# Seven calls of a software-pipelined loop body in other places: a six-layer local transformer on eight cores

## What was changed

It moves seven calls and changes nothing in any of them. TensorE: the second projection goes behind the transposes of the probabilities, ffn_out ahead of the fourth projection, the sixth projection ahead of out_project. The cyclic order of the fills of p_x stays what it was. VectorE: shares goes ahead of result, rotate 2 ahead of norms 0. ScalarE: ffn_affine goes behind exponentials, so that it stands just before the load of the Gelu table.

```diff
--- before.py
+++ after.py
@@ -2741,9 +2741,10 @@
                 def body(step):
                     if there(step + 2):
                         project(step + 2, 0)
-                        project(step + 2, 1)
                     if there(step):
                         turn_probs(step)
+                    if there(step + 2):
+                        project(step + 2, 1)
                     if there(step + 1):
                         turn_keys(step + 1)
                     if there(step + 2):
@@ -2752,10 +2753,10 @@
                         turn_queries(step + 1)
                     if there(step):
                         mix(step)
+                    if there(step - 2):
+                        ffn_out(step - 2)
                     if there(step + 2):
                         project(step + 2, 3)
-                    if there(step - 2):
-                        ffn_out(step - 2)
                     if there(step + 1):
                         scores(step + 1)
                     if there(step + 3):
@@ -2766,10 +2767,10 @@
                         project(step + 2, 4)
                     if there(step - 1):
                         ffn_turn(step - 1)
+                    if there(step + 2):
+                        project(step + 2, 5)
                     if there(step):
                         out_project(step)
-                    if there(step + 2):
-                        project(step + 2, 5)
                     if there(step - 1):
                         ffn_hidden(step - 1)
 
@@ -2912,10 +2913,10 @@
                         centre(step)
                     if there(step + 1):
                         scale_keys(step + 1)
+                    if there(step):
+                        shares(step)
                     if there(step - 1):
                         result(step - 1)
-                    if there(step):
-                        shares(step)
                     if there(step + 3):
                         edge(step + 3)
                     if there(step + 2):
@@ -2927,8 +2928,8 @@
                     if there(step - 1):
                         ffn_moments(step - 1)
                     if there(step + 2):
+                        rotate(step + 2, 2)
                         norms(step + 2, 0)
-                        rotate(step + 2, 2)
                     if there(step):
                         normalise(step)
                     if there(step - 2):
@@ -3062,11 +3063,10 @@
                         keep_mixed(step)
                     if there(step + 2):
                         values(step + 2, 4)
-                    if there(step - 1):
-                        ffn_affine(step - 1)
                     if there(step + 1):
                         exponentials(step + 1)
                     if there(step - 1):
+                        ffn_affine(step - 1)
                         act.preload_act_table(ACT.Gelu)
                     if there(step + 2):
                         values(step + 2, 5)
```

## The program it belongs to

```python
def l2norm(t):
    return t / jnp.maximum(jnp.linalg.norm(t, axis=-1, keepdims=True), 1e-12)
def attn_layer(x, Wqkv, qs, ksc, Wo):
    q, k, v = jnp.split(x @ Wqkv, 3, -1)
    q, k, v = (sh(q), sh(k), sh(v))
    q = l2norm(q) * qs
    k = l2norm(k) * ksc
    ...
    q = q * cos * scale + rotate_half(q) * sin * scale
    k = k * cos * inv + rotate_half(k) * sin * inv
    out = local_attention(q, k, v)
    out = out.transpose(0, 2, 1, 3).reshape(b, n, INNER)
    return out @ Wo
def ffn_layer(x, g, bln, W1, b1, W2, b2):
    mu = x.mean(-1, keepdims=True)
    var = ((x - mu) ** 2).mean(-1, keepdims=True)
    xn = (x - mu) / jnp.sqrt(var + 1e-05) * g + bln
    a, gate = jnp.split(xn @ W1 + b1, 2, -1)
    return a * jax.nn.gelu(gate, approximate=False) @ W2 + b2
for i in range(DEPTH):
    x = attn_layer(shift_tokens(x), Wqkv[i], q_scale[i], k_scale[i], Wo[i]) + x
    x = ffn_layer(shift_tokens(x), ln_g[i], ln_b[i], W1[i], b1[i], W2[i], b2[i]) + x
```

## The kernel as it stood

| what | before |
|---|---|
| median of three runs | 1417.79 us |
| the profiled execution, its own time | 1417.92 us |
| span of its slowest core (spans of the eight: 1402.4 to 1416.1) | 1416.1 us |
| TensorE matmul busy | 1187.0 us (84%) |
| TensorE weight load busy | 817.4 us (58%) |
| VectorE busy | 974.5 us (69%) |
| ScalarE busy | 785.6 us (55%) |
| GpSimd busy | 505.5 us (36%) |
| granted TensorE clock, all cores | 0.914 to 0.934 |

### Its profile

One profiled execution on the slowest core, in us unless ns is written; L12 is line 12 of the kernel. 1 busy time (PEld: TensorE's weight loads), 2 busy tenths in 40 slices (PEclk: granted clock), 3 DMA queues, 4 the chain that ended last, 5 costly groups with the idle time before them and its releaser, 6 DMA issues. The chain is left out here.

```text
span 1416.1 us, 39130 instructions; the slowest of 8 cores (1402.4 to 1416.1 us)
## 1 busy us (share of the span) xinstructions
PE 1187.0 (84%) x15647; PEld 817.4 (58%) x15647; DVE 974.5 (69%) x2047; ACT 785.6 (55%) x1297; POOL 505.5 (36%) x420
## 2 busy tenths in 40 slices
PE   5999999994849998888575789889888899789984
PEld 3566666663526775566343456656666666566663
DVE  2888888884357426666344778878888878878862
ACT  2788888883314333355322456667666666567662
POOL 0000000002100004000104787677776877767740
PEclk7899999997768999799677899999999999999996
DMA  5400000001300000000200223333333333333220
GB/s 166 115 19 19 20 19 19 20 12 44 92 3 1 1 0 1 1 3 3 89 14 1 64 79 92 88 80 88 84 98 81 84 93 82 98 78 83 55 65 12
DMA packets 70805, 73.17 MB, mean 52 GB/s; under 512 B 25867, under 2 KB 44577, under 8 KB 70370
## 3 DMA queue, kind: packets, MB, share of 16 engines
q1 hardware_dynamic: 70626, 70.68, 19.1%
HBM read 34.39 MB, written 2.95 MB: 26 GB/s over the span
## 5 line engine op out<-in xcount | busy, mean ns | idle before, releaser
L3092 POOL TENSOR_TENSOR loc_rot<-loc_rot,loc_part 128x512 f32<-128x512 f32 x120 | 153.6, 1281 | 149.2 <-DVE loc_part L2804 148.2
L2623 PE MATMUL loc_p_w<-local_wqkv,loc_sT 128*128 128x512 f32 x360 | 194.1, 631 | 6.7 <-DVE loc_part L2804 3.0
L634 DVE CUSTOM_DVE_ANT_0 att_biased<-att_p_s,time_bias 128x1024 f32<-128x1024 f32 x128 | 156.3, 1222 | 43.5 <-ACT att_probs L684 28.3
L3100 POOL TENSOR_TENSOR loc_rnorm<-loc_floor,minus_half 128x16 f32<-128x16 f32 x60 | 173.5, 2904 | 0.2
L684 ACT ACTIVATE att_probs<-att_biased,att_least 128x1024 f32<-128x1024 f32 x128 | 147.5, 1152 | 46.9 <-DVE att_least L634 43.0
L575 PE MATMUL att_p_t<-ident,att_probs 128*128 128x128 f32 x1024 | 142.5, 277 | 6.8 <-DVE att_pT L642 5.5
L575 PEld LDWEIGHTS att_p_t<-ident,att_probs 128*128 128x128 f32 x1024 | 118.2, 142 | 43.2 <-issue 15.8
L2802 DVE TENSOR_TENSOR loc_rot<-loc_p_w,local_table 128x512 f32<-128x512 f32 x120 | 82.3, 686 | 87.9 <-ACT loc_square L2963 79.1
L2963 ACT ACTIVATE loc_square<-loc_p_w 128x512 f32<-128x512 f32 x120 | 69.3, 607 | 83.8 <-PE loc_p_w L2623 83.6
L721 POOL COPY att_v<-v_all 128x64 f32<-128x64 f32 x16 | 3.8, 237 | 271.9 <-PE att_p_o L587 271.9
L642 DVE COPY att_pT<-att_p_t 128x512 f32<-128x512 f32 x128 | 87.8, 686 | 2.9 <-PE att_p_t L575 2.9
(11 more groups left out here) (426 smaller groups left out, 2545.7 us busy)
## 6 DMA issues: line engine op xcount, KB each, us to landing
loc_vw<-loc_v SPq DMA_DIRECT2D x478, 64.0 KB, 2.0
local_wqkv<-in_L_ffn_Wqkv SPq DMA_DIRECT2D x36, 256.0 KB, 3.7
local_wo<-in_L_ffn_Wo SPq DMA_DIRECT2D x6, 512.0 KB, 4.8
q_pair<-q_terms SPq DMA_DIRECT2D x48, 48.0 KB
k_pair<-k_terms SPq DMA_DIRECT2D x48, 48.0 KB
local_w<-in_L_ffn_W1p SPq DMA_DIRECT2D x6, 384.0 KB, 3.0
prj_xT<-in_L_attn_xT SPq DMA_DIRECT2D x2, 1024.0 KB, 9.2
expert_w<-in_L_ffn_w SPq DMA_DIRECT2D x1, 2048.0 KB, 11.2
```

Source lines behind the costliest of these rows:

```text
L634: dve.tensor_tensor_reduce(biased[:, t % 2, :], p_s[t % 2][:], g.time_bias[:, TB - 1 - t:TB - 1 - t + SEQ], 1.0, -NEG, ALU.add, ALU.min, l ...
L2623: pe.matmul(p_w[n % 2][:], sT[:, step % 2, 0:P], ly.wqkv[:, side(step), m * CH:(m + 1) * CH], start=True, stop=True)\
L3092: pool.tensor_tensor(rot[:, m], rot[:, m], part[:, m], ALU.add).then_inc(s_add, 1)
L3100: pool.tensor_tensor(rnorm[:, half], floor_[:, half], g.minus_half[:, 0:LOCAL_HEADS], ALU.pow).then_inc(s_pow, 1)
```

## Timing with the edit

New time over old: 0.9954, so close to no change.

The changed kernel took 1411.36 us (median of 20 runs) where the kernel before took 1418.03 (median of 20 as well). The ratio is 0.9954, with a 95% interval of 0.994 to 0.9967, so it is faster by 6.5 us of 1418, about 0.46%. In some executions the cores of a die show a lower granted clock and the time is longer; all ratios leave these out, so that the one with the second projection moved alone rests on three executions and the one with two moves undone on four.

What follows compares the result with a forecast made beforehand. The prediction took TensorE, busy 90.27 of 100 us, to bound the loop. From 12 us won at the key transposes it took some 3 us, net 9 to 10 us, giving 1408 us, between 1396 and 1423.

Steps and rivals of the forecast that it cites:

- TensorE sets the pace: In the loop: TensorE's matmuls are busy 90.27 of 100 us, VectorE 82.03, ScalarE 65.73, so TensorE's idle tenth counts.
- The gap at the key transposes is worth 12 us: At the key transposes: the second projection fills the wait for ScalarE's copy, 0.4 us a step, 12 us over 30 steps.
- Some of it goes back into the wait for GpSimd's scaled queries: At TensorE's 6.7 us wait in 4 of 20 steps: time won earlier partly returns there, within some 3 us off.
- The other moves take little by themselves: The moves besides the second projection's: each takes out little alone; no separate size was given.
- strongest way to the slower side: At ffn_hidden: ffn_affine, waiting for both exponentials, stalls TensorE some 0.5 us in 30 steps; without the keys' gain, 1433 us.
- the sixth projection ahead of out_project hides it: Around out_project: the sixth projection covers VectorE's later result, now behind the 1.21 us reduction of shares.
- ffn_out first lets x be updated sooner: At the next layer's shift: x is updated sooner, but the fourth projection comes later; no size was given.
- The holes in mix will not shrink: In mix: the holes without a shown cause, 14.8 us, stay; counted among reasons to take off some 3 us.
- The sum: Whole kernel: 12 us at the keys less some 3 us, net about 9 to 10 us, under one per cent.
- a gain of over 0.5%: Whole kernel: the outcome of being faster by over 0.5%, given a chance of 0.58.
- what had 0.27: Whole kernel: the outcome of a time within 0.5% of the kernel before, given a chance of 0.27.

## Review

### Why the prediction was right in its direction and its range, and what its sum missed

**The main cause.** The kernel gained 6.5 us because the second projection now fills the gap in which TensorE waited for ScalarE's copy of the transposed probabilities. That wait fell from 11.4 to 0.4 us for a core (mean of eight). With this move alone the kernel took 0.9908 of the time before (0.9873 to 0.9942), some 13 us less; without it the other six moves took 1.0023 (1.0007 to 1.0039). So this one move earns about twice what the change brought, and the other six give half of it back. The granted clock doesn't explain it: in the loop it was 0.973 with this move alone, and 0.979 to 0.985 in the three kernels without it, all of them slower.

**TensorE sets the pace** (the prediction's first step, from its busy time of 90 in 100 us): right as far as the one move shows, since filling a wait of TensorE shortened the kernel by about the wait's length. But the other engines are close behind: the waits for ScalarE's xn and GpSimd's queries grew as soon as TensorE came earlier or they came later.

**The gap at the key transposes is worth 12 us** (second step): right in mechanism and size, 11 us by the wait and 13 by the kernel with this move alone.

**Some of it goes back into the wait for GpSimd's scaled queries, as part of 3 us taken off**: right. That wait rose from 9.1 to 12.4 us, and to 11.9 with the second projection moved alone.

**The other moves take little by themselves** (the step that failed): they gave back some 6 us between them, and two of them did what the sum did not have.

The first is the affine of the feed-forward part (ffn_affine), put behind the exponentials. TensorE now waits 10.4 us a core for its output xn ahead of ffn_hidden, up to 0.7 us a body. The prediction had this as its strongest way to the slower side, at 0.5 us a step, and gave it no place in the sum. Its own rows gave less: the affine, which ended at 100.52 us before, would end near 102.0 where TensorE took its first weights at 101.87, some 0.13 us a step. What they left out is that the second exponential, come forward, has to wait for VectorE's difference, 0.61 us in the body shown, and the affine waits with it. The wait was there, and yet it cost no time, for the reason under the holes below.

The second is result, the addition to x on VectorE, put behind shares. The prediction said that the sixth projection ahead of out_project hides it. Putting result back ahead took off 5.5 us in a kernel with the affine early (0.9962 to 0.9923) and 4.3 us in one with it late (0.9954 to 0.9924, within the noise: 0.9884 to 0.9964). It acts at two places. The next transposes of the probabilities need its bank read out: from the first projection to them took 27.9 us in 26 bodies with result late and the affine early, 22.4 with both early, and 22.5 with both late, where the wait for xn covers it. And the load of the next layer's scales is issued behind the copy of x that needs result, so GpSimd's wait for the scales rose from 0.6 to 6.4 us, once a layer, and the scaled queries that TensorE waits for came later: the way from the third projection to the query transposes is 3 us longer in each pair of kernels. The sixth projection was not moved alone, so whether it hides anything is not shown.

**ffn_out first lets x be updated sooner** (said in one clause): no sign of it. The shift transposes waited 4.7 us for x before and 6.7 us after (mean of six cores).

**The holes in mix will not shrink**: wrong too, and to the other side. Mix is the product of probabilities and values, and its holes are waits of TensorE that no semaphore explains. They fell from 20.3 to 10.8 us. It is the affine's move that does it: in the four kernels that have the affine behind the exponentials the holes are 10.8, 11.8, 12.7 and 13.4 us, in the four that have it ahead 19.2, 19.6, 20.2 and 20.3, whatever stands elsewhere. So the late affine costs 10 us at one place and frees 7 to 9 at another. In all three pairs of kernels that differ by it alone it is close to nothing: moved alone 0.9982 in place of 1 (0.9967 to 0.9998), in the seven 0.9954 in place of 0.9962, and with result ahead 0.9924 in place of 0.9923.

**The sum.** Forecast was a gain of 9 to 10 us, measured are 6.5. The largest term was right; of those that were missing, 10 us lost and 7 to 9 won by the affine's move nearly cancel, which was luck, and the late result took some 4 to 5 more. The prediction came near for that reason, not because the other six moves were neutral. It gave the best chance, 0.58, to a gain of over 0.5%; measured is 0.46%, with an interval of 0.33 to 0.6, so on this line the case falls, if narrowly, in what had 0.27.

**What stays open.** The kernel with five moves, the affine's and result's undone (0.9923), and the one with a single move (0.9908) can't be told apart within their intervals, so whether ffn_out, the sixth projection and rotate 2 in their new places cost anything is not settled. Nor is, by the ratios alone, what result costs with the affine late. There the best evidence is a pair with the affine late and the second projection unmoved: with the affine's move only 0.9982 (0.9967 to 0.9998), with four more moves, result's among them, 1.0023 (1.0007 to 1.0039). That the scales are what makes the queries late was not tried by issuing their load earlier.

### What to carry to other kernels

A call moved into a wait of the busiest engine is worth about that wait, and can be forecast from one row. Before calls of another engine change places, compare each one's end with the moment at which the busiest engine takes its result, and count the waits that the calls ahead of it will meet in their new places: the affine had 1.35 us to spare, and stands now behind 1.15 us of exponentials and a wait of 0.61 us. A late update also reaches as far as the transfers queued behind the one that needs it. And with two suspects, all four kernels are needed: with the affine undone, the kernel did not gain, and one may think that result only took over; but undoing both gained no more than undoing result.

### What the runs showed of the hardware that was not expected

The holes in mix are not random. The page's "issue" is a wait that no semaphore explains; in this view of a body of the kernel with the second projection alone, mix has 128 matmuls and stands still ahead of the last two:

```profile
1082.08 1.47 PE L2681 MATMUL loc_p_o<-loc_vw,loc_pT 64*32 64x64 f32 x126
1085.58 0.30 PE L2681 MATMUL loc_p_o<-loc_vw,loc_pT 64*32 64x64 f32 x2 [2.03 <-issue]
```

Where a core has such a hole, it stands at the same instruction number as on the other cores, and the places are some 250 matmuls and weight loads (or a multiple of that) apart. The page of the kernel before has the queue that fits:

```profile
q8 instruction: 125, 2.05, 0.6%
```

125 packets for TensorE's 31,294 matmuls and weight loads (15,647 of each) are one for 250, of 16 KB each. By the trace's DMA records a hole in mix ends about 2.6 us after such a packet starts (2.2 to 3.1), while mix without a hole goes through all its 256 matmuls and weight loads in 1.58 us (the median in the changed kernel). So it looks as if mix, and in a smaller measure scores (7.1 us before), runs into the end of what has been fetched. The Trainium skill, page "Runtime: NRT & Kernel Launch", section "Instruction fetch mechanics", says that an engine's instructions come in blocks of 16 KiB, 256 instructions, over a queue of the sequencer's own; the packets here agree. It calls the cost of going from one block to the next mostly hidden; here, if the reading is right, it is 20 us of mix's time in a core, in 570 us of the loop, and the measurement decides for code as dense as this.

With all seven moves the holes that stood 172 to 176 instructions into mix were gone (18 on the eight cores before, none after). Of those at 200 to 202 there were 24 before and 11 after, while those near its end, at 224 to 254, stayed (48 and 46) and became about 0.25 us shorter. At the places of the first kind the packet started between 0.4 us ahead of mix and 1.4 us into it wherever there was a hole before, and 5.3 to 6.7 us ahead of mix on every core in the changed kernel. Why the packet is asked for earlier when TensorE has waited ahead of ffn_hidden, no run here shows. It wasn't tried to move mix against the page boundaries.

Loading a function table on ScalarE costs what the Trainium skill, page "ScalarE: Activation LUTs", section "What ACT_TABLE_LOAD costs", states for the load: 1283 ns there, 1283 ns here, the mean of the 40 loads from 900 to 1300 us in the kernel before. The drain of some 1380 ns that it adds does not show there: a load that began at 1081.48 us took 1.28 us, the exponentials ahead of it had ended at 1081.46, and the next activation started at 1082.77.
